# Local attention with the values stationary in four column tiles, and GpSimd's accumulation ahead of the low half of w1

### Which function is being tuned?

```python
xn = _layernorm(x)
# local attention, 16 heads of 8, each query sees keys within 16 positions
scores = jnp.einsum('bqhd,bqwhd->bhqw', Q * scale, Kw)
scores = jnp.where(valid[None, None, :, :], scores, -1e+30)
attn = jax.nn.softmax(scores, axis=-1)
ctx = jnp.einsum('bhqw,bqwhd->bqhd', attn, Vw).reshape(b, sq, e)
local_out = ctx @ out_w_loc.T + out_b_loc
# top 4 of 16 experts, 128 -> 512 -> 128
logits = -dist2 + jnp.einsum('bld,ed->ble', x, rw) + rb
topv, topi = jax.lax.top_k(logits, TOP_K)
hidden = jax.nn.gelu(jnp.einsum('bld,efd->blef', x, w1) + b1, approximate=False)
exp_out = jnp.einsum('blef,edf->bled', hidden, w2) + b2
fused = jnp.sum(softmax(topv)[..., None] * jnp.take_along_axis(exp_out, topi[..., None], axis=2), axis=2)
x = x + attention(xn) + fused
```

### What does the change do?

The values of a head (128 keys x 9) become the stationary operand, in one of four column tiles of TensorE, and the probabilities move; the result has 9 rows for each head at partitions 0, 32, 64 and 96. VectorE copies it out of PSUM, and two products with the constant `gather` turn it back to queries by heads, after which it is normalised as before. The last tile works on 32 queries everywhere. GpSimd's accumulation stands ahead of the low half of w1 in each slot. Two of the warm-up products write to the bank of the weighed values.

```diff
+LAST = S - QT * (NQ - 1)
...
+        weighed = sb("weighed", [P, 2 * QT])
...
+        def queries(tile):
+            return QT if tile < NQ - 1 else LAST
...
+        BACK = 2 * QT
...
             for s in range(E + 1):
-                if s + 1 < E:
-                    low_w1(s + 1)
                 if s >= 3:
...
                     g.tensor_tensor(acc[:, :], acc[:, :], prod[:, (s - 2) % 2, :], ALU.add).then_inc(acc_done, 1)
+                if s + 1 < E:
+                    low_w1(s + 1)
...
-                    nc.scalar.activation(prob[:, u % 2, 0:2 * GH * QT].rearrange("p (a c) -> p a c", a=2),
-                                         pair()[:, :, 0:GH * QT], ACT.Exp, scale=SCALE).then_inc(exp_done, 1)
+                    n = queries(u // 2)
+                    nc.scalar.activation(prob[:, u % 2, 0:2 * GH * n].rearrange("p (a c) -> p a c", a=2),
+                                         pair()[:, :, 0:GH * n], ACT.Exp, scale=SCALE).then_inc(exp_done, 1)
...
+            def copy_weighed(u):
+
+                n = queries(u // 2)
+                dve.wait_ge(pv_full, u + 1)
+                v.tensor_copy(weighed[:, 0:2 * n], bank(PV_BANK)[:, 0:2 * n]).then_inc(pv_copied, 1)
 
             def normalise(u):
                 tile, half = u // 2, u % 2
-                dve.wait_ge(pv_full, u + 1)
-                pv = ps[0:QT, PV_BANK, 0:2 * GH * VW].rearrange("p (h d) -> p h d", d=VW)
+                dve.wait_ge(back_full, u + 1)
+                n = queries(tile)
+                pv = ps[0:n, PV_BANK, BACK:BACK + 2 * GH * VW].rearrange("p (h d) -> p h d", d=VW)
...
                 if 0 <= u < UNITS0:
-                    normalise(u)
+                    copy_weighed(u)
...
                 if 0 <= u + 1 < UNITS0:
                     maximum(u + 1)
+                if 0 <= u < UNITS0:
+                    normalise(u)
...
             for i in range(WARM_UP):
-                mm(bank(MISC)[:, 0:P], ones[:, :], ones[:, :], start=True, stop=True)
+                mm(bank(MISC if i >= 2 else PV_BANK)[:, i % 2 * P:(i % 2 + 1) * P], ones[:, :], ones[:, :], start=True, stop=True)
...
             def scores_t(u):
...
-                    mm(pair()[:, a, 0:GH * QT], identb, band_k[:, band(tile), :], start=True, stop=False)
+                    dst = pair()[:, a, 0:GH * n]
+                    mm(dst.rearrange("p (h q) -> p h q", h=GH), identb,
+                       band_k[:, band(tile), :].rearrange("p (h q) -> p h q", h=GH)[:, :, 0:n], start=True, stop=False)
...
             def weigh(u):
...
                 for h in range(2 * GH):
-                    ins = mm(ps[0:QT, PV_BANK, h * VW:(h + 1) * VW], prob[:, u % 2, h * QT:(h + 1) * QT],
-                             vals[:, tile, (2 * GH * half + h) * VW:(2 * GH * half + h + 1) * VW], start=True, stop=True)
+                    row, at = 32 * (h % GH), h // GH * n
+                    ins = mm(ps[row:row + VW, PV_BANK, at:at + n],
+                             vals[:, tile, (2 * GH * half + h) * VW:(2 * GH * half + h + 1) * VW],
+                             prob[:, u % 2, h * n:(h + 1) * n], start=True, stop=True)
                 ins.then_inc(pv_full, 1)
+
+            def turn_back(u):
+
+                n = queries(u // 2)
+                pe.wait_ge(pv_copied, u + 1)
+                for a in range(2):
+                    ins = mm(ps[0:n, PV_BANK, BACK + a * GH * VW:BACK + (a + 1) * GH * VW], weighed[:, a * n:(a + 1) * n], gather,
+                             start=True, stop=True)
+                ins.then_inc(back_full, 1)
...
                 hidden(s, 2)
+                if 0 <= u < UNITS0:
+                    turn_back(u)
```

More of the change, by code:

```diff
@@ L245, in build @@
         (qk_full, v_full, v_ready, nat_ready, stackT_full, stack_act, stack_dve, s_full, nm_ready, shiftT_full, shift_ready,
-         t_full, exp_done, pv_full, norm_done, e_full, e_done, o_full, att_written, att_done, att_added, table_in) = sems(
+         t_full, exp_done, pv_full, pv_copied, back_full, norm_done, e_full, e_done, o_full, att_written, att_done, att_added, table_in) = sems(
             "qk_full v_full v_ready nat_ready stackT_full stack_act stack_dve s_full nm_ready shiftT_full shift_ready "
-            "t_full exp_done pv_full norm_done e_full e_done o_full att_written att_done att_added table_in")
+            "t_full exp_done pv_full pv_copied back_full norm_done e_full e_done o_full att_written att_done att_added table_in")
         (yT_full, x2_ready, xn2_ready, x2T_full, x2T_done, xq_full, xq_ready, xh1_ready, xl1_ready, f_full, f_done, ffn_full, ffn_read,
@@ L434, in context @@
                 act.wait_ge(e_full, tile + 1)
-                n = min(QT, S - QT * tile)
+                n = queries(tile)
                 copy(ctx_b[:, QT * tile:QT * tile + n], bank(MISC)[:, 0:n]).then_inc(e_done, 1)
@@ L700, in maximum @@
             def maximum(u):
-                p = u % 2
+                p, n = u % 2, queries(u // 2)
                 dve.wait_ge(s_full, u + 1)
-                link(v.tensor_reduce(mx[0:QT, p, 0:2 * GH], pair()[0:QT, :, :].rearrange("p a (h k) -> p (a h) k", k=P),
+                link(v.tensor_reduce(mx[0:n, p, 0:2 * GH], pair()[0:n, :, :].rearrange("p a (h k) -> p (a h) k", k=P),
                                      AX.X, ALU.max, negate=True))
-                m = mx[0:QT, p, 0:2 * GH].rearrange("p (a h) -> p a h", a=2)
-                link(v.tensor_copy(nm[0:QT, p, :, SPLIT:SPLIT + GH].bitcast(F32R), m))
-                v.tensor_tensor(nm[0:QT, p, :, SPLIT + GH:ROWS], m, nm[0:QT, p, :, SPLIT:SPLIT + GH],
+                m = mx[0:n, p, 0:2 * GH].rearrange("p (a h) -> p a h", a=2)
+                link(v.tensor_copy(nm[0:n, p, :, SPLIT:SPLIT + GH].bitcast(F32R), m))
+                v.tensor_tensor(nm[0:n, p, :, SPLIT + GH:ROWS], m, nm[0:n, p, :, SPLIT:SPLIT + GH],
                                 ALU.subtract).then_inc(nm_ready, 1)
@@ L713, in shift_rows @@
                 dve.wait_ge(shiftT_full, u + 1)
-                v.tensor_copy(q_st[SPLIT:ROWS, 2 * half:2 * half + 2, QT * tile:QT * (tile + 1)],
-                              ps[SPLIT:ROWS, SHIFT_BANK, 0:2 * QT].rearrange("p (a q) -> p a q", a=2)
+                n = queries(tile)
+                v.tensor_copy(q_st[SPLIT:ROWS, 2 * half:2 * half + 2, QT * tile:QT * tile + n],
+                              ps[SPLIT:ROWS, SHIFT_BANK, 0:2 * n].rearrange("p (a q) -> p a q", a=2)
                               ).then_inc(shift_ready, 1)
+            def copy_weighed(u):
+                n = queries(u // 2)
+                dve.wait_ge(pv_full, u + 1)
+                v.tensor_copy(weighed[:, 0:2 * n], bank(PV_BANK)[:, 0:2 * n]).then_inc(pv_copied, 1)
             def normalise(u):
                 tile, half = u // 2, u % 2
-                dve.wait_ge(pv_full, u + 1)
-                pv = ps[0:QT, PV_BANK, 0:2 * GH * VW].rearrange("p (h d) -> p h d", d=VW)
-                link(v.reciprocal(rs[0:QT, 0:2 * GH], pv[:, :, HD]))
+                dve.wait_ge(back_full, u + 1)
+                n = queries(tile)
+                pv = ps[0:n, PV_BANK, BACK:BACK + 2 * GH * VW].rearrange("p (h d) -> p h d", d=VW)
+                link(v.reciprocal(rs[0:n, 0:2 * GH], pv[:, :, HD]))
                 if tile >= 2:
                     dve.wait_ge(e_full, tile - 1)
-                v.tensor_tensor(ctx_n[0:QT, tile % 2, 64 * half:64 * (half + 1)].rearrange("p (h d) -> p h d", d=HD),
-                                pv[:, :, 0:HD], rs[0:QT, 0:2 * GH].unsqueeze(2).broadcast_to([QT, 2 * GH, HD]),
+                v.tensor_tensor(ctx_n[0:n, tile % 2, 64 * half:64 * (half + 1)].rearrange("p (h d) -> p h d", d=HD),
+                                pv[:, :, 0:HD], rs[0:n, 0:2 * GH].unsqueeze(2).broadcast_to([n, 2 * GH, HD]),
                                 ALU.mult).then_inc(norm_done, 1)
@@ L1015, in scores @@
                     pe.wait_ge(stack_dve, 2)
+                n = queries(tile)
                 for a in range(2):
                     g = 2 * half + a
-                    dst = pair()[0:QT, a, :]
-                    mm(dst, identb[0:QT, 0:QT], band_q[0:QT, band(tile), :], start=True, stop=False)
-                    ins = mm(dst.rearrange("p (h k) -> p h k", h=GH), q_st[0:SPLIT, g, QT * tile:QT * (tile + 1)],
+                    dst = pair()[0:n, a, :]
+                    mm(dst, identb[0:QT, 0:n], band_q[0:QT, band(tile), :], start=True, stop=False)
+                    ins = mm(dst.rearrange("p (h k) -> p h k", h=GH), q_st[0:SPLIT, g, QT * tile:QT * tile + n],
                              k_st[0:SPLIT, GH * g:GH * (g + 1), QT * tile:QT * tile + P], start=False, stop=True)
@@ L1027, in shifts @@
                     pe.wait_ge(stack_act, 6)
+                n = queries(u // 2)
                 for a in range(2):
-                    ins = tr(bank(SHIFT_BANK)[:, a * QT:(a + 1) * QT], nm[0:QT, u % 2, a, :], ident[0:QT, 0:QT])
```

(13 more changed lines are left out.)

### Where does the old version spend its time?

One profiled execution on the slowest core, in us unless ns is written; L12 is line 12 of the kernel. 1 busy time (PEld: TensorE's weight loads), 2 busy tenths in 40 slices (PEclk: granted clock), 3 DMA queues, 4 the chain that ended last, 5 costly groups with the idle time before them and its releaser, 6 DMA issues.

```text
span 246.3 us, 3092 instructions; the slowest of 8 cores (241.4 to 246.3 us)
## 1 busy us (share of the span) xinstructions
PE 226.4 (92%) x1132; PEld 148.1 (60%) x1132; DVE 107.5 (44%) x256; ACT 132.7 (54%) x199; POOL 44.6 (18%) x48
## 2 busy tenths in 40 slices
PE   8599998799999999999999999999898697878993
PEld 8448666476666666767667666675387444433522
DVE  2996551714437234153251431501246886761101
ACT  5516674866685676867767668573501501314360
POOL 6232022022404314033041240423200000000000
PEclk9857999999999999999999999999999999995697
DMA  6990593022063120218202202010000000000000
GB/s 120 329 327 27 158 233 83 3 86 85 0 176 102 66 85 3 85 48 199 98 0 85 74 14 85 3 43 3 0 0 0 3 0 0 0 0 0 4 11 11
DMA packets 7203, 16.29 MB, mean 66 GB/s; under 512 B 899, under 2 KB 1924, under 8 KB 6676
## 3 DMA queue, kind: packets, MB, share of 16 engines
q1 hardware_dynamic: 6724, 15.50, 21.0%
q10 hardware_dynamic: 464, 0.60, 1.2%
HBM read 15.93 MB, written 0.16 MB: 65 GB/s over the span
## 4 chain that ended last, share of the span: by engine, by line
PE 82%; DVE 11%; issue 3%; DMA 1%; ACT 1%; ACTq 0%
PE ps L954 23%; PE ps L939 6%; PE ps L1055 6%; PE ps L941 6%; PE ps L940 6%; PE ps L1043 4%; PE ps L1210 3%; PE ps L1223 3%; PE ps L1173 3%; PE ps L1019 2%; PE ps L1020 2%; DVE mx L821 2%; PE ps L1041 2%; PE ps L1029 2%; DMA x_in<-in_x 1%
## 5 line engine op out<-in xcount | busy, mean ns | idle before, releaser
L954 PE MATMUL ps<-hid_f,w_f 128*128 128x512 f32 x128 | 66.6, 606 | 2.5 <-issue 2.3
L430 ACT ACTIVATE hid_f<-ps,cols 128x512 f32<-128x512 f32 x64 | 42.5, 678 | 36.4 <-PE ps L941 36.4
L939 PE MATMUL ps<-xh_t,w_l 128*128 128x512 f32 x64 | 44.4, 693 | 0.0
L356 POOL TENSOR_TENSOR w_l<-w_f,w_h 128x512 fp32r<-128x512 f32 x16 | 20.9, 1305 | 124.6 <-ACT w_h L381 124.6
L419 ACT ACT_TABLE_LOAD x26 | 33.4, 1283 | 0.5
L722 DVE RECIPROCAL rs<-ps 96x8 f32<-96x8 f32 x12 | 2.4, 204 | 56.5 <-PE ps L1055 56.5
L954 PEld LDWEIGHTS ps<-hid_f,w_f 128*128 128x128 f32 x128 | 21.4, 190 | 8.8 <-issue 6.2
L941 PE MATMUL ps<-xl_t,w_h 128*128 128x512 f32 x64 | 25.7, 402 | 0.0
L940 PE MATMUL ps<-xh_t,w_h 128*128 128x512 f32 x64 | 25.7, 401 | 0.0
L1055 PEld LDWEIGHTS ps<-vals,prob 128*96 128x96 f32 x192 | 18.2, 165 | 6.1 <-issue 6.1
L939 PEld LDWEIGHTS ps<-xh_t,w_l 128*128 128x128 f32 x64 | 12.4, 193 | 13.2 <-issue 12.2
(11 more groups left out here) (222 smaller groups left out, 321.0 us busy)
## 6 DMA issues: line engine op xcount, KB each, us to landing
w_f<-in_w SPq DMA_DIRECT2D x32, 256.0 KB, 3.0
gate_b<-gates_scratch SPq DMA_DIRECT2D x4, 1024.0 KB, 7.4
cb<-in_c_b SPq DMA_DIRECT2D x1, 960.0 KB, 11.1
wts<-in_wts SPq DMA_DIRECT2D x1, 672.0 KB
turns<-in_c_rope SPq DMA_DIRECT2D x1, 512.0 KB, 12.3
x_in<-in_x SPq DMA_DIRECT2D x1, 256.0 KB, 3.7
wt_loc<-in_wt_loc ACTq DMA_DIRECT2D x1, 256.0 KB, 6.2
wt_cls<-in_wt_cls SPq DMA_DIRECT2D x1, 256.0 KB, 8.2
```

Source lines behind the costliest of these rows:

```text
L356: g.tensor_tensor(w1_l[:, e % 2, :], w1_f[:, e % WBUF, :], w1_h[:, e % 2, :].bitcast(F32), ALU.subtract).then_inc(w1_ready, 1)
L430: ins = nc.scalar.activation(hid_f[:, u % RING, :], bank(H_BANK + u % 2), ACT.Gelu, bias=b1[:, u:u + 1])
L939: mm(dst, w1_l[:, s % 2, fs], xh_t[:, :], start=True, stop=False)
L954: mm(bank(Y_BANK), w2_f[:, s % WBUF, f * P:(f + 1) * P], hid_f[:, u % RING, :], start=f == 0, stop=f == FC - 1).then_inc(chunk_done, 1)
```

### How long did it take before?

| | before |
|---|---|
| median of 3 runs | 250.03 us (248.28 to 250.14) |
| the profiled execution's own time | 248.08 us |
| its span on the slowest core | 246.3 us (the cores: 241.4 to 246.3) |
| TensorE busy | 226.4 us, 92% |
| ScalarE / VectorE / GpSimd busy | 132.7 / 107.5 / 44.6 us |
| weighing of values, 192 instructions (L1055) | 17.4 us busy, mean 226 ns |
| its weight loads | 18.2 us busy, mean 165 ns |

### What did the forecast say?

The prediction took TensorE to bound the expert loop. It summed 3.7 us from ten units and 1.6 us from the last tile to 5.3 us, took off 1.3 us for joints, and forecast 246.0 us, from 243 to 250.

### Faster or slower?

The edit saved 2.9% of the run time.

| | before | after |
|---|---|---|
| median time | 249.22 us (4 runs, 248.28 to 250.14) | 241.80 us (4 runs, 240.52 to 244.23) |
| ratio | | 0.9706, 95% interval 0.9632 to 0.9779 |
| the profiled execution's own time, span of its slowest core | 248.08, 246.3 us | 244.23, 242.4 us |
| median span of the cores, over all runs taken | 243.7 us | 237.7 us |
| TensorE busy | 226.4 us | 221.5 us |

The kernel became 3% faster, 7.4 us by the medians; 246.0 us was predicted. Ratios leave out runs of a slower state, over 1.5% above the fastest of the same kernel or with one die over 1% behind the other at a lower clock; medians take in every run.

A forecast was written before the change was run, and what follows sets the result against it.

The forecast's parts named there:

- Neither is on the path: Expert loop: VectorE's copy hides behind scores and a hidden chunk, GpSimd's accumulation moves into idle time; neither priced.
- TensorE busy for 10.00 of 10 us: Expert loop: TensorE bounds the kernel, so what leaves its stream shortens the span and what joins lengthens it.
- The net gain of the column tiles, 0.37 us a unit: Weighing of values: 1.30 us falls to 0.6 us, turn back adds 0.33 us; 3.7 us over ten units.
- 0.6 predicted: New weighing: sixteen short instructions, column tiles side by side, estimated to hold TensorE 0.6 us a unit.
- 0.33 predicted: Turn back to queries: four instructions with loads of 96, four sixteenths of 1.30 us, 0.33 us.
- The 1.3 us taken off for joints: TensorE's stream: 1.3 us deducted from the 5.3 us sum for new joints.
- The last tile, 0.8 us for each of its two units: Last tile's two units: loads, products and mask shrink to a third, gaining 0.8 us each, 1.6 us.

### Why was the prediction wrong: right direction, too little gain?

**The main cause.** The kernel got faster for two reasons that support each other. The values are weighed in four column tiles (their results stand at partitions 0, 32, 64 and 96) that work side by side: sixteen instructions hold TensorE for 0.45 us instead of 1.30 us, and with the same products all in one column tile they take 1.42 us and the kernel 251.4 us instead of 241.8 us, above the 249.2 us of before. And GpSimd's accumulation no longer stands where VectorE prepares the maxima for TensorE. The local attention runs in twelve units (six tiles of queries, two halves of the heads), one in each pass of the expert loop. From the first unit to the end of layer 0 it took 133.7 us before, 132.1 us with the new order of GpSimd alone, 131.4 us with the column tiles and small last tile alone, 128.3 us with all. Alone the two give 1.6 and 2.3 us, together 5.4 us.

**"Neither is on the path", of VectorE's new copy and of GpSimd's order: the failed step.** The prediction gave both no price. The copy is hidden, as said: it takes 0.36 us and ends 1.1 us before the turn back, the products that read it, starts. The order of GpSimd is not. Before, a cast of 96x8 that needs 0.17 us took 0.64 to 0.69 us in nine of twelve units, because it had to wait for the end of GpSimd's accumulation, and TensorE then waited 0.09 to 0.15 us for the maxima and held the products that turn them, the shifts, for 0.22 instead of 0.16 us. With only the two GpSimd operations exchanged, the kernel took 0.986 of its time before (0.978 to 0.994) and layer 0 1.6 us less. Undone in the changed kernel, the old order costs 3.1 us of layer 0 and 3.7 us by the medians, as the subtraction behind the cast then takes 1.19 us instead of 0.16 us in seven units and the cast 0.98 to 1.22 us in four. The prediction left the long cast out of its rows, and took "TensorE busy for 10.00 of 10 us" for proof that no engine is waited for. A wait of 0.1 us hides in that number, since the modelled end of the product ahead of it reaches over it (147.19 + 0.39 = 147.58, while the shifts start at 147.52 after their wait).

The Trainium skill, page "SBUF — State Buffer", section "Who interferes with whom", says that a VectorE copy or cast in a two-port mode shares a port pair with GpSimd, and so does an operation with two inputs in SBUF beside a GpSimd instruction that reads SBUF; that whoever comes first holds the pair for the whole instruction; and that reductions do not contend on this chip. The traces agree: the waiting cast ends 0.03 us and the waiting subtraction 0.02 us after GpSimd's operation, and the reduction from PSUM takes 1.22 us with GpSimd beside it or not.

**The net gain of the column tiles, 0.37 us a unit: right in size, by parts that made up for each other.** With GpSimd's order the same on both sides, a pass of the loop takes 9.82 or about 9.93 us with the old weighing and 9.45 and 9.56 us with the new: 0.37 us. The parts were off: weighing 0.45 us (0.6 predicted), turn back 0.28 us (0.33 predicted), and 0.18 us in two joints and 0.02 us in the scores, which the 0.37 us of the prediction did not hold.

**The 1.3 us taken off for joints: too small for the joints, too large for the sum.** At 0.20 us a unit the joints and the scores cost 2.4 us in twelve units, but the weighing and the turn back were overpriced by the same 0.20 us a unit. So nothing had to be taken off the 0.37 us.

**The last tile, 0.8 us for each of its two units: wrong.** Against full width even the sign was: with 96 queries in the last tile and all else changed, layer 0 takes 127.8 us instead of 128.3 us. Four score products took 1.23 us with 32 loaded columns and 0.93 us with 96. With these products alone at 96, 0.4 of the 0.5 us came back. Why they cost more is not shown: part of it lies where products of 32 rows or columns meet full ones (a hidden product holds the stream 0.32 us ahead of the small shifts and 0.24 us ahead of the full ones), but each of the four holds it 0.25 to 0.35 us also beside another of its own width. All that the two units kept of the gain against the old kernel is about 0.1 us (3.8 us for the column tiles and the small tile together, less ten units at 0.37 us). The Trainium skill's page "TensorEngine Tiling (Array Packing)", section "Key Properties", states that changing the tiling mode drains TensorE. The dearer 0.09 us ahead of the nine-column loads fits it; the same 0.09 us behind the turn back, which loads 96 columns, does not come from it, nor does the cost between two products of 32 columns.

**The sum and the range.** Layer 0 gave 4.3 us for the column tiles in twelve full units, 1.6 us for GpSimd and -0.5 us for the small last tile: 5.4 us. The prediction took 4.0 us off 250.03 us (249.22 us with a fourth run), all of it for the column tiles and the last tile, which gave 3.8 us. That these agree is luck: the deduction for joints that needed none and the gain of the last tile that was not there nearly cancel. What was missing is GpSimd's 1.6 us and a part outside layer 0.

The medians moved by 7.4 us, so another 2 us lie outside layer 0. Layer 1 is unchanged and takes 60.9 us on average over the cores in both profiled executions. But the time is the slowest core's. The median core moved by 6.0 us (243.7 to 237.7), the mean slowest core by 7.3 us (247.6 to 240.3). Before, each of 15 runs had a slowest core with a mean granted clock under 0.957; in the run that was profiled its layer 1 ran about 10 us at half clock and took 63.8 us, where the other cores took 59.7 to 61.4 us. After, it was one run of four, and in the two variants with another last tile two of seven. This fits a fall that hits the slowest core less often, but four runs and a mean do not show it, and no kernel that only shifts the start of layer 1 was tried: the 2 us stay open. The range, 243 to 250 us, missed by 1.2 us; the miss of GpSimd's 1.6 us and the part outside layer 0 are each larger than that.

### What carries over to other kernels?

Small matrices as the stationary operand pay when their products go to different column tiles; in one tile the same swap made a pass of the loop 0.60 us longer than the old weighing did (10.42 against 9.82 us). Before an operation of GpSimd is called off the path, look at how long small VectorE operations beside it take against their shortest, and read the bound engine's waits from distances between starts, not from its busy share. Cutting a product from 96 loaded columns to 32 can cost time: try the full width.

### What did the runs show of the hardware beyond that?

A VectorE operation of 0.16 to 0.17 us grew to 0.64 or 1.19 us, by whatever was left of the GpSimd operation that it met; which operation is hit changes when the stream speeds up. So the same order of GpSimd cost 1.6 us in the old kernel and 3.1 us in the faster one.

The wait does not add to the operation's own time: a cast of 0.17 us that met GpSimd ended 0.02 to 0.03 us after it in every unit of the kernel before where they met, not 0.17 us after. So a meeting of up to about 0.14 us is free. The changed kernel lives by that: in seven of its units the low half of w1 ends 0.11 to 0.16 us after the cast's start, and the cast takes 0.17 us, or 0.18 us where it is 0.16 us. If the cast came 0.1 us earlier against GpSimd, it would take about 0.1 us longer, by an estimate from these rows; no run tried it.

Sixteen instructions with 96 moving columns took 0.45 us over four column tiles and 1.42 us in one, 3.2 times as long, joints included.
